# A two-block cross-attention decoder on one core: the softmax maxima split ahead of the transpose, and three helper operations moved from GpSimd to VectorE

## The chip, the cores and the metric

The kernel runs on 1 core of one Trainium2 chip. The metric is the device time of one execution in microseconds (us). The kernel before took 1972.05 us, the median of 3 runs (1968.18 to 1974.12). Engine names in the profile are PE (TensorE), DVE (VectorE), ACT (ScalarE), POOL (GpSimd) and SP (the sync engine, which issues most DMAs).

## The reference

Input x is 2 x 1024 x 256 in float32. Two decoder blocks run on it; only the self-attention of the first one is touched here. It has 16 heads of 64, no mask, and takes the layer-normed x for queries, keys and values:

```python
h = _layernorm(x, ln1_g, ln1_b)
q = (h @ wq).reshape(B, S, 16, 64)          # k and v alike
attn = jnp.einsum('bihd,bjhd->bhij', q, k) * 64 ** -0.5
attn = jax.nn.softmax(attn, axis=-1)        # 1024 x 1024 for each of 2 x 16
out = jnp.einsum('bhij,bjhd->bihd', attn, v).reshape(B, S, 1024)
x = out @ wo + bo + x
```

Behind it stand a cross-attention over 77 context rows, a gated feed-forward layer, and the second block (causal self-attention with heads of 16, cross-attention, feed-forward).

## The kernel before

The stage in question is the function `wide_attention`. It works on pairs of heads (G = 2) of one batch element: 8 pairs g by 2 batch elements b are 16 passes, `both(g, b)`. The first two and the last two passes are written out, the twelve between are a hardware loop of two passes per turn.

One pass has 16 steps, two for each unit u = 0 to 7. Step s = (h, kt) takes 512 queries (half h of the tokens) and 128 keys (tile kt). `scores` makes, for both heads, three float32r products (high and low parts of k and q) and a fourth one that adds the negated row maximum, taken from two rows of `m_rows`. ScalarE takes the exponential into one of four `p_buf` buffers. `weighted` multiplies it with the values into `out`. GpSimd adds the exponentials of a half up into `acc` (L1224, 128 x 1024 values each), and the denominators are later a product of `acc` with ones.

Between those steps PE fills three further PSUM banks (`front`) with what a later pass needs, in an order given by the table `lanes`: in each unit one to three items `("m", qt, half)`, products of q and k for the row maxima (both heads, one bank each), and then one of the projections k, q, v, the turn `t`, or the denominators `den`. An "n" item belongs to the next pass. DVE empties the banks in the same order: a maximum over 512 columns for each bank of an m item (L1136), the low parts of k and q (L1120), copies of v (L1130). `wait_free` makes PE wait until the bank it is about to fill has been emptied, by a count of emptied banks (`drained`). With three banks and two per m item, the second m item of a unit always needs a bank of the first.

When the 16 maxima of a half are there, `join` makes them one row set: DVE reduces them to `m_row` (L1156), PE turns it ("t", L939) into 8 rows of PSUM, and DVE writes from there the negated high part (L1145) and the rest (L1147) into `m_turned`. SP copies these with four DMAs (L863) into `m_rows`. The join of half 0 stands behind the last m item of unit 5, its turn in unit 6; the join of half 1 stands behind the m item of unit 1, its turn in the same unit.

GpSimd has, besides the adds, `split_w` (the low part of the next pair's weights, 128 x 512, L1193, in every second pass, behind step 13) and `normalise` (the output of the pass before times the reciprocals, 128 x 512, L1199, at steps 0 and 8). DVE has the reciprocals (L1163) in units 2, 3, 6 and 7.

Of the kernel before, what the change touches and what calls it, by code (L numbers as in the profile page):

```python
# [20 lines left out]
F32 = mybir.dt.float32  # L21
# [622 lines left out]
def wide_attention(nc, name, hT, ident, ones, w, oT, spare):  # L644
# [16 lines left out]
    CHUNKS = NT // HALF  # L661

# [123 lines left out]
    with ExitStack() as ctx:  # L786
# [22 lines left out]
        m_turned = sb("m_turned", [G * QH, 2, P], F32R)  # L809
# [13 lines left out]
        joined, m_high = sem("joined"), sem("m_high")  # L823
# [20 lines left out]
        NMAX = 2 * G  # L844

        with nc.Block() as block:
            @block.sync
            def _(sp):
# [38 lines left out]
            def _(pe):  # L887
                def wait_free(g, b, item, *made_of):

                    at = 2 * g + b if isinstance(g, int) else 2 + b  # L890
                    counts = [DRAINED[at, part, 0] for part in made_of]
                    for k in range(2 if item[0] == "m" else 1):
                        by, value = FREE[at, item, k]
                        if by == "den":
                            pe.wait_ge(den_taken, value if isinstance(g, int) else shifted(value, g, HALVES))
                        elif by == "front":
                            counts.append(value)
# [52 lines left out]
                def front_item(g, b, item):  # L950
# [3 lines left out]
                    wait_free(g, b, item)  # L954
# [9 lines left out]
                def scores(g, b, s):  # L964
                    h, kt = divmod(s, KT)
                    if s == 0:
                        if is_first(g, b):
                            pe.wait_ge(ones_set, 2)
                            pe.wait_ge(drained, drained_count(g, b, ("q", 1)))
                    if kt == 0:  # L970
                        pe.wait_ge(max_in, lin(g, b, DMA * NMAX * HALVES, DMA * NMAX * (h + 1)))
# [33 lines left out]
                def both(g, b):  # L1005
# [18 lines left out]
                    if is_last(g, b):  # L1024
                        weighted(g, b, STEPS - 2)
                        weighted(g, b, STEPS - 1)
                        wait_free(g, b, ("den", 1))
# [81 lines left out]
            def _(dve):  # L1109
                def split_h(c):  # L1110
# [12 lines left out]
                def front_item(g, b, item):  # L1123
# [16 lines left out]
                    else:  # L1140
                        if not (is_first(g, b) and item[1] == 0):
                            dve.wait_ge(max_in, lin(g, b, DMA * NMAX * HALVES, DMA * NMAX * item[1]))
                        dve.wait_ge(front_full, filled_count(g, b, item))
                        rows = fr[0:G * QH, 0:P]
                        dve.tensor_scalar(m_turned[:, 0, :], rows, -1.0, None, ALU.mult).then_inc(m_high, 1)  # L1145
                        dve.wait_ge(m_high, lin(g, b, HALVES, item[1] + 1))
                        dve.scalar_tensor_tensor(out=m_turned[:, 1, :], in0=rows, scalar=-1.0,  # L1147
                                                 in1=m_turned[:, 0, :].bitcast(F32), op0=ALU.mult,
                                                 op1=ALU.subtract).then_inc(drained, 1)

                def join(g, b, h, count):

                    if not (is_first(g, b) and h == 0):
                        dve.wait_ge(front_full, filled_count(*((g, b, ("t", 0)) if h else (*before(g, b), ("t", 1)))))
# [1059 lines left out]
```

## Time and profile before

| what | before |
|---|---|
| median of 3 runs | 1972.05 us |
| the profiled execution | 1968.18 us |
| its span, first to last instruction | 1966.3 us |
| mean granted TensorE clock | 0.96 |
| PE busy | 1784.3 us (91%) |
| DVE busy | 1143.7 us (58%) |
| POOL busy | 923.3 us (47%) |
| ACT busy | 794.2 us (40%) |

The span is shorter than the execution's own time by 1.9 us, which lies around the first and last instruction. The first self-attention goes from about 35 us to 857 us of the span. Busy times are unions over an engine's instructions; where one instruction starts before the former has ended, as PE's always do, start times tell more than durations. In the rows of a timeline the first number is the start, the second the length of the whole merged group (xN), and square brackets hold the idle time of that engine just before it and what ended it.

### The profile page before, as it was taken

To read this page: it belongs to the slowest core of one execution; us is meant where nothing else is said; L and a number is where in the kernel's file an instruction comes from. 1 tells how busy PE (TensorE), PEld (TensorE's weight loads), DVE (VectorE), ACT (ScalarE), POOL (GpSimd) and SP (SyncE) were. 2 spreads that over 40 slices of the span, in tenths; PEclk is the share of its full clock that TensorE was granted. 3 is DMA by queue.
4 is the path that set the end of the run, shared out by engine and by line. 5 is a ranking of instruction groups with operands and counts; after the bars stand their busy time and mean duration, and the time that the engine had idled before them with its cause. 6 is when DMAs were issued, how large, how long until landed. Compare 5 with 4: busy or idle time off the path is not lost. (4 is left out here: it accounts for less than half of the span.)

```text
span 1966.3 us, 29515 instructions
## 1 busy us (share of the span) xinstructions
PE 1784.3 (91%) x10124; PEld 1118.4 (57%) x10124; DVE 1143.7 (58%) x2101; ACT 794.2 (40%) x1315; POOL 923.3 (47%) x807
## 2 busy tenths in 40 slices
PE   3799999999999999979999989996899886898799
PEld 2455555555555555557555768884444435565678
DVE  4566666666666666524566343346788834686601
ACT  3244444444444444412444233221466671354340
POOL 1267777777777777840122200201356554466010
PEclk9799999999999999989999989996899988899999
DMA  1000000000000000040000010102344420000101
GB/s 54 6 4 7 4 6 3 6 3 6 3 6 3 6 3 1 1 120 25 1 1 1 1 35 22 33 12 45 69 81 82 75 40 23 9 1 1 33 15 43
DMA packets 49824, 43.69 MB, mean 22 GB/s; under 512 B 18304, under 2 KB 44444, under 8 KB 49727
## 3 DMA queue, kind: packets, MB, share of 16 engines
q1 hardware_dynamic: 45375, 35.86, 8.2%
q0 software_dynamic: 4352, 6.56, 1.6%
q8 instruction: 58, 0.95, 0.2%
q14 instruction: 39, 0.32, 0.1%
HBM read 22.84 MB, written 2.24 MB: 13 GB/s over the span
## 5 line engine op out<-in xcount | busy, mean ns | idle before, releaser
L1224 POOL TENSOR_TENSOR x<-x,sa_p_buf 128x1024 f32<-128x1024 f32 x192 | 456.2, 2376 | 149.5 <-ACT sa_p_buf L1055 139.0
L1136 DVE TENSOR_REDUCE sa_mx<-sa_front 128x1 f32<-128x512 f32 x512 | 328.8, 686 | 153.9 <-PE sa_front L934 153.2
L1055 ACT ACTIVATE sa_p_buf<-sa_score 128x512 f32<-128x512 f32 x512 | 276.0, 597 | 314.2 <-PE sa_score L984 295.2
L997 PE MATMUL sa_out<-sa_p_buf,sa_v_buf 128*64 128x512 f32 x1024 | 246.2, 602 | 0.0
L1716 POOL TENSOR_TENSOR x<-x,bias_out 128x1024 f32<-128x1024 f32 x24 | 55.7, 2350 | 267.5 <-POOLq L1901 152.0
L528 ACT ACTIVATE sa_p_buf<-sa_score 128x1024 f32<-128x1024 f32 (+1 forms) x160 | 141.1, 937 | 89.2 <-PE sa_score L476 89.1
L342 DVE TENSOR_REDUCE sa_mx<-sa_front 128x1 f32<-128x512 f32 (+1 forms) x256 | 155.9, 650 | 24.7 <-PE sa_front L283 21.8
L934 PE MATMUL sa_front<-sa_k_hi,sa_q_hi 64*128 64x512 f32 x512 | 129.6, 502 | 10.7 <-DVE sa_mx L1136 9.3
L1605 POOL TENSOR_TENSOR ca_probs<-ca_s_sb,ca_inv 128x616 f32<-128x616 f32 x64 | 77.9, 1218 | 127.4 <-DVE ca_inv L1539 127.4
L934 PEld LDWEIGHTS sa_front<-sa_k_hi,sa_q_hi 64*128 64x128 f32 x512 | 48.4, 185 | 149.2 <-issue 50.8
L997 PEld LDWEIGHTS sa_out<-sa_p_buf,sa_v_buf 128*64 128x64 f32 x1024 | 65.0, 136 | 115.4 <-issue 84.9
L1163 DVE RECIPROCAL x<-x 128x128 f32<-128x128 f32 x128 | 111.9, 918 | 29.1 <-ACT x L1068 29.1
L283 PE MATMUL sa_front<-sa_k_top,sa_q_top 59*128 59x128 f32 (+4 forms) x576 | 86.4, 367 | 40.4 <-DVE sa_mx L342 29.5
L1224 POOL TENSOR_TENSOR x<-sa_p_buf 128x1024 f32<-128x1024 f32 x32 | 75.6, 2362 | 76.4 <-ACT sa_p_buf L1055 76.4
L283 PEld LDWEIGHTS sa_front<-sa_k_top,sa_q_top 33*128 33x128 f32 (+1 forms) x576 | 53.0, 204 | 102.3 <-DVE sa_mx L342 82.9
L1734 PE MATMUL po_prod<-w_out,o 128*128 128x256 f32 x384 | 91.1, 396 | 21.2 <-PEq L415 11.6
L580 POOL TENSOR_SCALAR_AFFINE_SELECT sa_p_buf<-sa_p_buf 128x128 f32<-128x128 f32 x256 | 65.1, 292 | 96.1 <-ACT sa_p_buf L528 96.0
L980 PE MATMUL sa_score<-sa_q_hi,sa_k_hi 64*128 64x512 f32 x512 | 101.9, 394 | 0.0
L980 PE MATMUL sa_score<-sa_q_hi,sa_k_lo 64*128 64x512 f32 x512 | 101.2, 390 | 0.0
L980 PE MATMUL sa_score<-sa_q_lo,sa_k_hi 64*128 64x512 f32 x512 | 101.1, 390 | 0.0
L984 PE MATMUL sa_score<-sa_m_rows,sa_one_rows 64*128 64x512 f32 x512 | 101.0, 389 | 0.0
L1462 ACT ACTIVATE ca_turned<-ca_t_ps 128x1024 f32<-128x1024 f32 x64 | 65.5, 1023 | 77.7 <-PE ca_t_ps L1408 77.7
(188 smaller groups left out, 3332.9 us busy)
## 6 DMA issues: line engine op xcount, KB each, us to landing
x<-in_x SPq DMA_DIRECT2D x8, 512.0 KB, 7.7
sa_q_stack<-sa_hi SPq DMA_DIRECT2D x64, 64.0 KB, 2.3
sa_k_stack<-sa_hi SPq DMA_DIRECT2D x64, 64.0 KB, 2.4
sa_m_rows<-sa_m_turned SPq DMA_DIRECT2D x128, 2.0 KB
ff_w<-in_L_xattn_ff_w SPq DMA_DIRECT2D x16, 128.0 KB, 2.1
sa_k_top<-sa_hi POOLq DMA_DIRECT2D x32, 64.0 KB, 2.6
sa_q_top<-sa_hi POOLq DMA_DIRECT2D x32, 64.0 KB, 2.6
sa_q_stack<-sa_lo SPq DMA_DIRECT2D x32, 64.0 KB, 2.4
```

The lines of the kernel that those rows point to most:

```text
L283: mm = pe.matmul(bank(i, item, u)[:, c0 + lo_k:c0 + hi_k], q_top[base:base + rows_of, b, r, at], k_top[base:base + rows_of, b, r, k0 + lo_ ...
L342: dve.tensor_reduce(mx[:, b, j, place:place + 1], fr[u][:, 0:n], AX.X, ALU.max).then_inc(drained, 1)
L528: nc.scalar.activation(p_buf[:, n % NPB, 2 * r:2 * r + 2, 0:cols], score_ps[r][:, :, 0:cols], ACT.Exp, scale=SCALE).then_inc(exp_done, 1)
L934: pe.matmul(front_ps[bank(item, j)][:], q_hi[r, b, qt * P:(qt + 1) * P], k_hi[r, b, half * HALF:(half + 1) * HALF], start=True, stop=True) ...
L980: pe.matmul(score_ps[(s * G + j) % NSCORE][:], ks[r, b, keys], qs[r, b, queries], start=(part == 0), stop=False, skip_group_check=True)
L984: pe.matmul(score_ps[(s * G + j) % NSCORE][:], one_rows[r, :], m_rows[r, b, queries], start=False, stop=True, skip_group_check=True).then_ ...
L997: mm = pe.matmul(out_ps[64 * j:64 * j + 64, :], v_buf[:, b, kt, 64 * j:64 * j + 64], p_buf[:, s % NPB, j, :], start=(kt == 0), stop=(kt == ...
L1055: nc.scalar.activation(p_buf[:, s % NPB, j, :], score_ps[n % NSCORE][:], ACT.Exp, scale=SCALE).then_inc(exp_done, 1)
L1136: dve.tensor_reduce(mx[:, b, j, qt, half:half + 1], front_ps[bank(item, j)][:], AX.X, ALU.max).then_inc(drained, 1)
L1163: dve.reciprocal(recip[:, h, at], recip[:, h, at]).then_inc(inverted, 1)
L1224: nc.gpsimd.tensor_tensor(acc[:, h], prev, cur, ALU.add).then_inc(added, 1)
L1734: mm = pe.matmul(prod[i % NPROD][:, t, :], src[:, k, at:at + P], wt[:, k, :], start=(k == 0), stop=(k == KN - 1))
```

## The change

- The join has three steps now. DVE takes the larger of two maxima with a `scalar_tensor_tensor`, negates it into the high part (`tensor_scalar`), and makes the low part (`scalar_tensor_tensor`), all on 128 x 8 values in SBUF, each waiting for the one before. PE turns 16 rows at once, DVE copies them out of PSUM in one instruction, and SP moves them with two DMAs.
- `split_w` and `normalise` are on DVE, as `scalar_tensor_tensor` with a factor of 1.0. `split_w(g+1)` stands at the end of unit 6, behind the turn; `normalise` stands in unit 0 (half 0) and unit 4 (half 1) of the next pass, behind the m items.
- `wait_free` waits for each of the two banks of an m item by itself; both waits still stand ahead of the first product. The wait for `("q", 1)` at step 0 is in every pass.

```diff
@@ wide_attention
+        m_parts = sb("m_parts", [P, G, 2, QH], F32R)
-        m_turned = sb("m_turned", [G * QH, 2, P], F32R)
+        m_turned = sb("m_turned", [2 * G * QH, P], F32R)
@@ sync: maxima
                     for j in range(G):
-                        for part in range(2):
-                            row = j * dh + part
-                            sp.dma_start(m_rows[row:row + 1, b, h * HALF:(h + 1) * HALF].bitcast(F32),
-                                         m_turned[j * QH:(j + 1) * QH, part, :].bitcast(F32)).then_inc(max_in, DMA)
+                        r, row = j * 2 * QH, j * dh
+                        sp.dma_start(m_rows[row:row + 2, b, h * HALF:(h + 1) * HALF].bitcast(F32),
+                                     m_turned[r:r + 2 * QH, :].bitcast(F32)).then_inc(max_in, DMA)
@@ tensor
                 def maxima(g, b, item):
                     _, qt, half = item
-                    wait_free(g, b, item, ("q", qt // QH), ("k", half))
+                    wait_free(g, b, item, 0, ("q", qt // QH), ("k", half))
+                    wait_free(g, b, item, 1)
...
                 def turn(g, b, item):
-                    pe.wait_ge(joined, lin(g, b, HALVES, item[1] + 1))
-                    pe.transpose(front_ps[bank(item)][0:G * QH, 0:P], m_row[:].rearrange("p g t -> p (g t)"),
-                                 ident[:]).then_inc(front_full, 1)
+                    pe.wait_ge(m_step, lin(g, b, HALVES * MSTEP, MSTEP * (item[1] + 1)))
+                    parts = m_parts[:].bitcast(F32).rearrange("p g s t -> p (g s t)")
+                    pe.transpose(front_ps[bank(item)][0:2 * G * QH, 0:P], parts, ident[:]).then_inc(front_full, 1)
@@ vector
+                def split_w(g):
+                    dve.wait_ge(w_high, g + 1)
+                    dve.scalar_tensor_tensor(out=w_lo[:], in0=wqk[:], scalar=1.0, in1=w_hi[:].bitcast(F32), op0=ALU.mult,
+                                             op1=ALU.subtract).then_inc(w_split, 1)
...
-                        rows = fr[0:G * QH, 0:P]
-                        dve.tensor_scalar(m_turned[:, 0, :], rows, -1.0, None, ALU.mult).then_inc(m_high, 1)
-                        dve.wait_ge(m_high, lin(g, b, HALVES, item[1] + 1))
-                        dve.scalar_tensor_tensor(out=m_turned[:, 1, :], in0=rows, scalar=-1.0,
-                                                 in1=m_turned[:, 0, :].bitcast(F32), op0=ALU.mult,
-                                                 op1=ALU.subtract).then_inc(drained, 1)
+                        dve.tensor_copy(m_turned[:], fr[0:2 * G * QH, 0:P]).then_inc(drained, 1)
...
                     dve.wait_ge(drained, count)
-                    dve.tensor_reduce(m_row[:], mx[:, b, :, h * QH:(h + 1) * QH, :], AX.X, ALU.max).then_inc(joined, 1)
+                    dve.scalar_tensor_tensor(out=m_row[:], in0=mx[:, b, :, at, 0], scalar=LOWEST, in1=mx[:, b, :, at, 1],
+                                             op0=ALU.max, op1=ALU.max).then_inc(m_step, 1)
+                    dve.wait_ge(m_step, lin(g, b, done, MSTEP * h + 1))
+                    dve.tensor_scalar(m_parts[:, :, 0, :], m_row[:], -1.0, None, ALU.mult).then_inc(m_step, 1)
+                    dve.wait_ge(m_step, lin(g, b, done, MSTEP * h + 2))
+                    dve.scalar_tensor_tensor(out=m_parts[:, :, 1, :], in0=m_row[:], scalar=-1.0,
+                                             in1=m_parts[:, :, 0, :].bitcast(F32), op0=ALU.mult,
+                                             op1=ALU.subtract).then_inc(m_step, 1)
...
+                def normalise(g, b, h):
+                    dve.wait_ge(inverted, lin(g, b, 4 * HALVES, 4 * (h + 1)))
+                    dve.wait_ge(out_taken, lin(g, b, HALVES, h + 1))
+                    dst = out_cols(g, b, h)
+                    dve.scalar_tensor_tensor(out=dst, in0=dst, scalar=1.0, in1=recip[:, h, :], op0=ALU.mult,
+                                             op1=ALU.mult).then_inc(scaled, 1)
...
+                        if u == 0 and not is_first(g, b):
+                            normalise(*before(g, b), 0)
+                        if u == 4 and not is_first(g, b):
+                            normalise(*before(g, b), 1)
+                        if u == UNITS - 2 and splits(g, b):
+                            split_w(g + 1)
                     if is_last(g, b):
+                        normalise(g, b, 0)
                         for piece in range(4):
                             invert(g, b, 1, piece)
+                        normalise(g, b, 1)
@@ gpsimd (the same two functions, as tensor_tensor, and their calls)
-                def split_w(g):
-                def normalise(g, b, h):
-                        if s == STEPS - 3 and splits(g, b):
-                            split_w(g + 1)
```

How the change moves instructions shows in three places. The first is DVE in the loop, pass b = 0, at the join of half 0 behind unit 5. `sa_mx` are the maxima, `sa_m_row` and `sa_m_parts` the joined ones. Before:

```order
L1136 TENSOR_REDUCE sa_mx<-sa_front 128x1 [waits sa0_front_full]
L1155 REGISTER_ALU [waits sa0_front_full]
L1156 TENSOR_REDUCE sa_m_row<-sa_mx 128x8 [waits sa0_drained]
L1135 REGISTER_ALU
L1136 TENSOR_REDUCE sa_mx<-sa_front 128x1 [waits sa0_front_full]
```

The same place of DVE with the change, where the first line is the three steps' first:

```order
L1157 SCALAR_TENSOR_TENSOR sa_m_row<-sa_mx 128x8 [waits sa0_drained]
L1159 REGISTER_ALU
L1160 TENSOR_SCALAR sa_m_parts<-sa_m_row 128x2x4 [waits sa0_m_step]
L1161 REGISTER_ALU
L1162 SCALAR_TENSOR_TENSOR sa_m_parts<-sa_m_row,sa_m_parts 128x2x4 [waits sa0_m_step]
L1141 REGISTER_ALU
L1142 TENSOR_REDUCE sa_mx<-sa_front 128x1 [waits sa0_front_full]
```

One instruction became three in a row, still ahead of the maxima of unit 6. The second place is DVE a little later, units 6 and 7 of the same pass: reciprocals, the turned maxima, and the first maxima of unit 7. Before:

```order
L1163 RECIPROCAL x<-x 128x128 [waits sa0_den_taken]
L1163 RECIPROCAL x<-x 128x128
L1142 REGISTER_ALU
L1143 REGISTER_ALU [waits sa0_max_in]
L1145 TENSOR_SCALAR sa_m_turned<-sa_front 8x128 [waits sa0_front_full]
L1146 REGISTER_ALU
L1147 SCALAR_TENSOR_TENSOR sa_m_turned<-sa_front,sa_m_turned 8x128 [waits sa0_m_high]
L1135 REGISTER_ALU
L1136 TENSOR_REDUCE sa_mx<-sa_front 128x1 [waits sa0_front_full]
```

And with the change, the same place of DVE:

```order
L1171 RECIPROCAL x<-x 128x128 [waits sa0_den_taken]
L1171 RECIPROCAL x<-x 128x128
L1148 REGISTER_ALU
L1149 REGISTER_ALU [waits sa0_max_in]
L1150 CAST sa_m_turned<-sa_front 16x128 [waits sa0_front_full]
L1112 REGISTER_ALU
L1113 SCALAR_TENSOR_TENSOR sa_w_lo<-sa_wqk,sa_w_hi 128x512 [waits sa0_w_high]
L1141 REGISTER_ALU
L1142 TENSOR_REDUCE sa_mx<-sa_front 128x1 [waits sa0_front_full]
```

The turned maxima take one instruction instead of two, and the split of the weights has come in behind them, ahead of unit 7's maxima. The third place is POOL in the loop, end of pass b = 0 and start of pass b = 1; `sa_w_lo` is the split, `o` the normalised output, and the lines with `x` are adds. Before:

```order
L1193 TENSOR_TENSOR sa_w_lo<-sa_wqk,sa_w_hi 128x512 [waits sa0_w_high]
L1215 REGISTER_ALU
L1222 REGISTER_ALU [waits sa0_exp_done]
L1224 TENSOR_TENSOR x<-x,sa_p_buf 128x1024 [waits sa0_added]
L1215 REGISTER_ALU
L1222 REGISTER_ALU [waits sa0_exp_done]
L1224 TENSOR_TENSOR x<-x,sa_p_buf 128x1024 [waits sa0_added]
L1196 ISA
L1197 ISA [waits sa0_inverted]
L1199 ISA [waits sa0_out_taken]
L1199 TENSOR_TENSOR o<-o,x 128x512
```

With the change POOL has adds alone there, up to the first add of pass b = 1:

```order
L1235 TENSOR_TENSOR x<-x,sa_p_buf 128x1024 [waits sa0_added]
L1226 REGISTER_ALU
L1233 REGISTER_ALU [waits sa0_exp_done]
L1235 TENSOR_TENSOR x<-x,sa_p_buf 128x1024 [waits sa0_added]
L1226 REGISTER_ALU
L1230 ISA [waits sa0_exp_done]
L1235 TENSOR_TENSOR x<-sa_p_buf 128x1024 [waits sa0_front_full]
```

Both the split and the normalising have left POOL's queue.

## Rows read from the trace of the kernel before

**Rows 1.** Busy time by stretch: one pass; busy of each engine, then granted clock.
```profile
179.60:228.00 48.40, 48.30 (x294) 26.29 (x292) 32.48 (x53) 22.58 (x41) 35.83 (x17) 1.00 0.01 2
```

**Rows 2.** Timeline of PE's weight loads, second m item of units 6 and 7.
```profile
410.48 0.19 PEld L934 LDWEIGHTS sa_front<-sa_k_hi,sa_q_hi 64*128 64x128 f32 x2 [0.29 <-DVE sa_mx L1136]
...
415.18 0.19 PEld L934 LDWEIGHTS sa_front<-sa_k_hi,sa_q_hi 64*128 64x128 f32 x2 [0.28 <-DVE sa_mx L1136]
```

**Rows 3.** Timeline of DVE, unit 5 of one pass to unit 0 of the next.
```profile
404.36 2.57 DVE L1136 TENSOR_REDUCE sa_mx<-sa_front 128x1 f32<-128x512 f32 x4 [1.60 <-PE sa_front L934]
...
409.73 2.56 DVE L1136 TENSOR_REDUCE sa_mx<-sa_front 128x1 f32<-128x512 f32 x4 [2.60 <-PE sa_front L934]
412.21 1.75 DVE L1163 RECIPROCAL x<-x 128x128 f32<-128x128 f32 x2
413.88 0.22 DVE L1145 TENSOR_SCALAR sa_m_turned<-sa_front 8x128 fp32r<-8x128 f32 x1
...
414.44 3.84 DVE L1136 TENSOR_REDUCE sa_mx<-sa_front 128x1 f32<-128x512 f32 x6
...
425.87 0.69 DVE L1120 TENSOR_TENSOR sa_k_lo<-sa_front,sa_k_hi 128x512 fp32r<-128x512 f32 x1 [1.87 <-ACT sa_k_hi L1046]
```

**Rows 4.** Timeline of POOL in the same stretch.
```profile
406.52 4.83 POOL L1224 TENSOR_TENSOR x<-x,sa_p_buf 128x1024 f32<-128x1024 f32 x2 [2.85 <-ACT sa_p_buf L1055]
411.90 4.82 POOL L1224 TENSOR_TENSOR x<-x,sa_p_buf 128x1024 f32<-128x1024 f32 x2 [0.55 <-ACT sa_p_buf L1055]
```

**Rows 5.** Timeline of ACT, exponentials of step 13.
```profile
411.94 1.08 ACT L1055 ACTIVATE sa_p_buf<-sa_score 128x512 f32<-128x512 f32 x2 [0.19 <-PE sa_score L984]
```

**Rows 6.** Timeline of all engines, join of half 1 and its turn.
```profile
428.86 0.17 DVE L1156 TENSOR_REDUCE sa_m_row<-sa_mx 128x8 f32<-128x16 f32 x1
...
429.28 0.08 PEld L939 LDWEIGHTS sa_front<-ident,sa_m_row 128*8 128x8 f32 x1 [0.36 <-DVE sa_m_row L1156]
...
429.70 4.83 POOL L1224 TENSOR_TENSOR x<-x,sa_p_buf 128x1024 f32<-128x1024 f32 x2 [2.44 <-ACT sa_p_buf L1055]
```

**Rows 7.** Timelines of POOL and DVE in a later stage, SBUF to SBUF.
```profile
870.81 4.67 POOL L1716 TENSOR_TENSOR x<-x,bias_out 128x1024 f32<-128x1024 f32 x2
...
871.62 1.57 DVE L1789 TENSOR_SCALAR po_var_eps<-po_mean_var 128x2 f32<-128x2 f32 x1
...
873.67 2.28 DVE L1800 TENSOR_SCALAR po_normed<-x,po_mean_var,po_inverse 128x256 f32<-128x256 f32 x2
...
878.52 0.17 DVE L1789 TENSOR_SCALAR po_var_eps<-po_mean_var 128x2 f32<-128x2 f32 x1
...
1650.59 5.44 DVE L1789 TENSOR_SCALAR po_var_eps<-po_mean_var 128x2 f32<-128x2 f32 x1
...
1656.50 0.73 DVE L1800 TENSOR_SCALAR po_normed<-x,po_mean_var,po_inverse 128x256 f32<-128x256 f32 x2
```

**Rows 8.** Timeline of DVE and POOL at the stage's start, two SBUF inputs each.
```profile
35.88 1.22 DVE L1112 TENSOR_TENSOR sa_h_lo<-hT,sa_h_hi 128x1024 fp32r<-128x1024 f32 x1 [2.96 <-ACT sa_h_hi L1039]
...
38.17 1.27 POOL L1193 TENSOR_TENSOR sa_w_lo<-sa_wqk,sa_w_hi 128x512 fp32r<-128x512 f32 x1 [36.55 <-ACT sa_w_hi L1036]
39.07 1.46 DVE L1112 TENSOR_TENSOR sa_h_lo<-hT,sa_h_hi 128x1024 fp32r<-128x1024 f32 x1 [1.97 <-ACT sa_h_hi L1039]
...
39.50 0.80 PE L915 MATMUL sa_front<-sa_h_hi,sa_w_hi 128*128 128x512 f32 x1 [5.84 <-POOL sa_w_lo L1193]
```

**Rows 9.** Groups by form: a 128 x 512 difference of two SBUF operands on DVE.
```profile
L1972 DVE TENSOR_TENSOR ff_w_lo<-ff_w,ff_w_hi 128x512 fp32r<-128x512 f32 x8 | 5.5, 682 | 5.8 <-ACT ff_w_hi L1946 5.8
```

**Rows 10.** Timeline of PE, denominators behind the last pass.
```profile
849.39 1.97 PE L946 MATMUL sa_front<-x,ones 128*64 128x512 f32 x4 [5.09 <-POOL x L1224]
```

**Rows 11.** Timeline of PE, the v item of units 4 and 7, first pass.
```profile
106.33 3.68 PE L925 MATMUL sa_front<-sa_wv,hT 128*128 128x128 f32 x16 [1.38 <-DVE sa_mx L1136]
...
126.23 2.05 PE L925 MATMUL sa_front<-sa_wv,hT 128*128 128x128 f32 x16
```

**Rows 12.** Busy time by stretch around the first of them, last but two the clock.
```profile
106.00:109.00 3.00, 2.67 (x13) 0.58 0.00 0
```

More of the change, by code:

```diff
@@ L661, in wide_attention @@
     CHUNKS = NT // HALF
+    LOWEST = -3.0e38
     lanes = {
@@ L822, in wide_attention @@
         max_in = sem("max_in")
-        joined, m_high = sem("joined"), sem("m_high")
+        m_step = sem("m_step")
         score_full = sem("score_full")
@@ L843, in wide_attention @@
         NPROJ = 4
-        NMAX = 2 * G
+        MSTEP = 3
         with nc.Block() as block:
@@ L887, in _, with wait_free @@
             def _(pe):
-                def wait_free(g, b, item, *made_of):
+                def wait_free(g, b, item, k, *made_of):
                     at = 2 * g + b if isinstance(g, int) else 2 + b
+                    by, value = FREE[at, item, k]
                     counts = [DRAINED[at, part, 0] for part in made_of]
[L892 to L897, printed above, removed]
+                    if by == "den":
+                        pe.wait_ge(den_taken, value if isinstance(g, int) else shifted(value, g, HALVES))
+                    elif by == "front":
+                        counts.append(value)
                     if counts:
@@ L953, in front_item @@
                         return
-                    wait_free(g, b, item)
+                    wait_free(g, b, item, 0)
                     if item[0] in ("q", "k"):
@@ L1141, in front_item @@
                         if not (is_first(g, b) and item[1] == 0):
-                            dve.wait_ge(max_in, lin(g, b, DMA * NMAX * HALVES, DMA * NMAX * item[1]))
+                            dve.wait_ge(max_in, lin(g, b, DMA * G * HALVES, DMA * G * item[1]))
                         dve.wait_ge(front_full, filled_count(g, b, item))
-                        rows = fr[0:G * QH, 0:P]
-                        dve.tensor_scalar(m_turned[:, 0, :], rows, -1.0, None, ALU.mult).then_inc(m_high, 1)
-                        dve.wait_ge(m_high, lin(g, b, HALVES, item[1] + 1))
-                        dve.scalar_tensor_tensor(out=m_turned[:, 1, :], in0=rows, scalar=-1.0,
-                                                 in1=m_turned[:, 0, :].bitcast(F32), op0=ALU.mult,
-                                                 op1=ALU.subtract).then_inc(drained, 1)
+                        dve.tensor_copy(m_turned[:], fr[0:2 * G * QH, 0:P]).then_inc(drained, 1)
                 def join(g, b, h, count):
-                    if not (is_first(g, b) and h == 0):
-                        dve.wait_ge(front_full, filled_count(*((g, b, ("t", 0)) if h else (*before(g, b), ("t", 1)))))
+                    at = slice(h * QH, (h + 1) * QH)
+                    done = HALVES * MSTEP
                     dve.wait_ge(drained, count)
-                    dve.tensor_reduce(m_row[:], mx[:, b, :, h * QH:(h + 1) * QH, :], AX.X, ALU.max).then_inc(joined, 1)
+                    dve.scalar_tensor_tensor(out=m_row[:], in0=mx[:, b, :, at, 0], scalar=LOWEST, in1=mx[:, b, :, at, 1],
[6 more added lines that the diff above has]
+                                             op1=ALU.subtract).then_inc(m_step, 1)
                 def invert(g, b, h, piece):
@@ L1211, in both @@
                         if kt == 0:
-                            if not is_first(g, b):
-                                normalise(*before(g, b), h)
                             continue
@@ L1224, in both @@
                         nc.gpsimd.tensor_tensor(acc[:, h], prev, cur, ALU.add).then_inc(added, 1)
-                        if s == STEPS - 3 and splits(g, b):
-                            split_w(g + 1)
-                    if is_last(g, b):
-                        normalise(g, b, 0)
-                        normalise(g, b, 1)
                 walk(pool, nothing, both)
```

14 lines of the change are left out of this document (4 added, 10 removed).

## The prediction

> **What bounds the kernel now.** I began with the busy time by stretch. One pass of the first self-attention lasts 48.40 us, PE is busy for 48.30 of them at the full granted clock, DVE for 32.48 and POOL for 35.83 [rows 1]. So what is taken from POOL or DVE in a pass gives nothing by itself, and what makes PE wait is lost whole. Next I read where PE has no slack against DVE. The weight load of the second m item of a unit ends an idle piece that a maximum of DVE closed, in unit 6 and in unit 7 [rows 2]: it needs the bank that the first maximum of the unit empties. That maximum starts at 409.73 in unit 6 and at 414.44 in unit 7, takes about 0.69, and PE follows some 0.06 later [rows 2, 3]. Whatever delays one of these two first maxima delays PE by the same amount. Then I looked at what stands ahead of them on DVE with the change, and at what POOL does at that moment. POOL runs two adds from 406.52 to 411.35 and two more from 411.90 on [rows 4]; the join of half 0 comes at 406.97, behind the four maxima that start at 404.36 [rows 3], in the middle of the first add. Last I looked for DVE instructions that meet a POOL instruction, since three of the moved ones work from SBUF to SBUF.
>
> **What a DVE instruction pays beside POOL.** A `tensor_scalar` on 128 x 2 values takes 0.17 us when POOL is idle. One that starts at 871.62, with POOL in the first of two equal instructions (870.81 to 875.48, so the first ends near 873.15), takes 1.57 and ends at 873.19. The pair that starts at 873.67 takes 2.28 instead of 0.73. Another takes 5.44: it was passed over more than once [rows 7]. So such an instruction stands still until POOL's current one is over, and has then only some 0.03 to 0.04 left of its 0.17; the other 0.14 pass while it is held. With two SBUF inputs the trace has one meeting: the difference on 128 x 1024 takes 1.22 alone and 1.46 when it starts at 39.07 beside a POOL instruction that ends at 39.44 [rows 8]. If it is held until then, and 0.14 of it pass meanwhile, it loses 39.44 - 39.07 - 0.14 = 0.23; the row shows 0.24. If the two merely shared, at half speed each, it would lose about half of that, 0.12.
>
> The Trainium skill says the same of both kinds (SBUF — State Buffer, § Who interferes with whom): a DVE instruction in a two-port mode, or one with two SBUF inputs against a GpSimd instruction that reads SBUF, fully blocks until the other is done, whoever is first. By that rule the trace agrees with its 1.57 and 1.46, and the sum is the one below; were the two-input kind free, it would be that of the second case under the rivals. That it speaks against this change is why I give it weight: the three join steps and what left POOL are all of these kinds.
>
> **Join of half 0 (unit 5).** One reduction of one input becomes three instructions, of which the first and third read two SBUF inputs and the second is a `tensor_scalar`. The first asks at 406.97 and is held until the first add ends, 406.52 + 4.83 / 2 = 408.93; it ends near 408.96. The second asks at 408.99 and would need SBUF at 409.13, when the next add has begun; it is held to 411.35 and ends at 411.38. The third runs from 411.41 to 411.58, since POOL's next add comes at 411.90 [rows 4]. The first maximum of unit 6 starts at 411.61 instead of 409.73, so PE loses 1.88 us. There are 15 such joins (passes 1 to 15 prepare the next one): 28.2 us. Bounds: nothing, if the join gets through by 409.73, and 15 x 4.3 if it is held for one more add. I take 1.88, the place where the rows put it.
>
> **Split of the weights (unit 6, every second pass, 7 times).** Two instructions between 413.88 and 414.44 become one; the nearest row is L1145 with 0.22 [rows 3]. Behind it comes the split, 0.68 by the same shape on DVE [rows 9]. All of unit 6 being 1.88 late, the copy ends at 415.98 and the split asks at 416.01. Step 13's exponentials, which end at 413.02 [rows 5], are as late as PE, 414.90, and POOL starts its add 0.15 behind that as it does now, so it is busy from about 415.05 to 417.46. The split is held until then and ends at 417.46 + 0.68 - 0.14 = 418.00. Unit 7's first maximum would start at 414.44 + 1.88 = 416.32 and starts at 418.03: 1.71 us, 7 times, 12.0 us. Bounds: 0.40 without a block (0.22 + 0.03 + 0.68 + 0.03 less the 0.56 there now), 2.8 in all, and 2.8 each with a whole add ahead, 19.6. I take 1.71.
>
> **Join of half 1 (unit 1).** Here POOL is idle until 429.70 [rows 6]. The three steps take 3 x 0.17 and two gaps of 0.03, to 429.43 instead of 429.03, and the turn's load, now at 429.28, comes at about 429.49: 0.2 us in 14 passes, 2.8 us (bounds 0 and 5.6, since the load was nearly due anyway).
>
> **The clock.** The first pass shows what a gap can cost: after idle 1.38 the product of v takes 3.68 instead of 2.05 us, at a granted clock of 0.58 in that stretch, so part of it ran at 1.2 GHz [rows 11, 12]. There will be 15 + 7 = 22 new gaps of 1.7 to 1.9. Each may cost nothing or 1.63, in sum 0 to 36 us; I take one in four, 9 us.
>
> **Gains.** At the start PE waited 5.84 for POOL's split, which ran 1.27 from 38.17 [rows 8]; on DVE it takes 0.68, PE starts 0.6 earlier. At the end of the last pass PE waited 5.09 for POOL's last add [rows 10]. POOL loses one `normalise` there, 1.27 by the POOL row of that shape [rows 8], but two of 0.68 on DVE now compete with its adds: I take 0, bounds -1.3 and +0.1. The very last one is 0.6 shorter on DVE. Sum 1.2 us. `normalise` within a pass stands where DVE idles 1.87 before 425.87 [rows 3], so 0.68 is hidden; held by a whole add it would cost 2.4 + 0.68 - 1.87 = 1.2. I take 0.
>
> **At nothing**: the second wait of an m item and the wait at step 0 (both for counts reached earlier, or the same last count as now, and PE's issue runs ahead; bound 0.05 us for each of 192 in the loop, 10 us); two DMAs instead of four (their rows are wanted some 5 us later); 16 turned rows instead of 8, hidden by the same 128 columns.
>
> **Sum.** 28.2 + 12.0 + 2.8 + 9 - 1.2 = 50.8 us. On the profiled execution's 1968.2 us that is 2019.0. The median of the runs before is 3.9 above that execution; I forecast 2022 us, 2.5% slower.
>
> **Rivals.**
> *Two-input instructions are not held by POOL* (only the `tensor_scalar` is). For it: one meeting alone bears on them, and it shows 0.24 us; against it: that 0.24 is what a full block gives. Then the join's second step is held from 407.14 to 408.93, the third ends at 409.16, before 409.73, and costs nothing. What is left is 2.8 + 2.8 - 0.6 - 1.3 - 0.6 = +3.1: 1971.3 on the profiled execution, 1975 us.
> *The same, but the `tensor_scalar` is passed over at 408.93*, as the one of 5.44 us was [rows 7]: +1.9 in 15 joins, 28.5 more, 2004 us, or 2010 with some clock loss.
> *POOL's relief decides, and the kernel is faster.* The mechanism is the end of the stage: the last add comes 1.27 earlier, PE's denominators still find the full clock (1.97 us at present [rows 10], and about half of that then), the last `normalise` saves 0.6 and the start 0.6: -3.5, and if both 0.2 and 0.40 us terms are hidden, 1968.5 us. It decides only if no moved instruction is held at all, and even so it gives less than 0.3%; to beat that the passes themselves would have to get shorter, of which the 48.30 of 48.40 [rows 1] says no.
> *It is worse*: a join held for one more add in each pass, or the clock falling in most gaps: 2050 to 2075 us.
>
> **How the numbers follow.** A measurement of this kernel can tell about 0.3% (6 us) from no change. Full block as summed: 0.66, by itself 1998 to 2052 us. Not held: 0.13. Passed over: 0.07. Relief decides: 0.08, of which 0.05 reach beyond 0.3%. Worse: 0.06. The time is that of the first case. The range goes from 1974, which takes in the upper part of the not-held case, to 2052. Faster than 0.3%: 0.05. Within: 0.13 + 0.03 = 0.16. Slower: 0.79.
>
> **What would show it.** The lengths of the three join steps in unit 5: the first some 2.0 us and the second 2.4 us, or all three 0.17. The split of the weights at 2 us, or at 0.7. PE's idle time before the second m item of unit 6, 1.9 us, put down to a maximum of DVE; a pass of some 50.5 us with b = 1 and 52.2 with b = 0, besides the clock. The turn of half 1 0.2 later behind its step. Half-clock stretches inside the loop, of which there is none now. If the passes stay at 48.4 to 48.8 us, the block of two-input instructions is the step that failed.

## The result, and the profile after

| what | before | after |
|---|---|---|
| median of four runs each | 1970.12 us | 2005.49 us |
| lowest and highest | 1966.87 to 1974.12 us | 2004.56 to 2005.80 us |
| the profiled execution | 1968.18 us | 2007.0 us |
| its span | 1966.3 us | 2005.3 us |
| PE busy | 1784.3 us | 1788.9 us |
| DVE busy | 1143.7 us | 1238.4 us |
| POOL busy | 923.3 us | 874.5 us |

The change makes the kernel slower: ratio 1.0178, 95% interval 1.0156 to 1.0199. PE has the same work and 39 us more of span. Behind this stage every kernel here runs the same code, and yet that part takes from 1098.7 us (mean granted clock 0.95) to 1112.2 us (0.94) in the profiled executions, so effects of a few us are read from the passes and not from whole times. DVE's busy time grew by 95 us, about twice the 49 that POOL lost; much of it is time in which an instruction stood still.

Busy time by stretch, two neighbouring passes of the changed kernel, b = 0 and then b = 1 (length, busy of PE, weight loads, DVE, ACT, POOL, then the granted clock, DMA share, GB/s):

```profile
184.33:236.19 51.86, 48.78 (x293) 26.43 (x291) 39.54 (x58) 22.57 (x41) 33.26 (x14) 1.00 0.01 1
236.19:286.45 50.26, 48.60 (x292) 26.45 (x290) 37.60 (x57) 22.06 (x40) 33.26 (x14) 1.00 0.03 9
```

Against 48.40 us [rows 1] a pass lost 3.46 or 1.86 us, and the granted clock is the full one in both. POOL is busy less than before and DVE more. Neither of them is the bound; PE's busy time stays at 48.6 to 48.8 (48.3 before) while the pass grows, so PE waits. Where, the timeline of its weight loads shows, at the second m item of units 6 and 7 in a pass with b = 0:

```profile
427.61 0.19 PEld L935 LDWEIGHTS sa_front<-sa_k_hi,sa_q_hi 64*128 64x128 f32 x2 [1.86 <-DVE sa_mx L1142]
...
433.91 0.19 PEld L935 LDWEIGHTS sa_front<-sa_k_hi,sa_q_hi 64*128 64x128 f32 x2 [1.85 <-DVE sa_mx L1142]
```

Both idle pieces were 0.28 to 0.29 us [rows 2]: 1.57 us more at each. And this is what DVE does ahead of them, in its timeline:

```profile
419.93 2.57 DVE L1142 TENSOR_REDUCE sa_mx<-sa_front 128x1 f32<-128x512 f32 x4 [1.60 <-PE sa_front L935]
422.54 1.95 DVE L1157 SCALAR_TENSOR_TENSOR sa_m_row<-sa_mx 128x8 f32<-128x8 f32 x1
424.52 0.17 DVE L1160 TENSOR_SCALAR sa_m_parts<-sa_m_row 128x8 fp32r<-128x8 f32 x1
424.73 2.22 DVE L1162 SCALAR_TENSOR_TENSOR sa_m_parts<-sa_m_row,sa_m_parts 128x8 fp32r<-128x8 f32 x1
426.88 2.56 DVE L1142 TENSOR_REDUCE sa_mx<-sa_front 128x1 f32<-128x512 f32 x4
429.35 1.75 DVE L1171 RECIPROCAL x<-x 128x128 f32<-128x128 f32 x2
431.02 0.21 DVE L1150 CAST sa_m_turned<-sa_front 16x128 fp32r<-16x128 f32 x1
431.17 2.09 DVE L1113 SCALAR_TENSOR_TENSOR sa_w_lo<-sa_wqk,sa_w_hi 128x512 fp32r<-128x512 f32 x1
433.18 3.84 DVE L1142 TENSOR_REDUCE sa_mx<-sa_front 128x1 f32<-128x512 f32 x6
```

The timeline of POOL in the same stretch (the second line is the second add of the pair):

```profile
422.10 4.83 POOL L1235 TENSOR_TENSOR x<-x,sa_p_buf 128x1024 f32<-128x1024 f32 x2 [2.84 <-ACT sa_p_buf L1056]
...
424.54 2.38 POOL L1235 TENSOR_TENSOR x<-x,sa_p_buf 128x1024 f32<-128x1024 f32 x1
...
430.33 2.38 POOL L1235 TENSOR_TENSOR x<-x,sa_p_buf 128x1024 f32<-128x1024 f32 x1 [0.50 <-ACT sa_p_buf L1056]
```

Steps 1 and 3 work on eight values a partition and take 1.95 and 2.22 us: each ends within 0.05 us of the end of one of POOL's two adds. The split starts inside the add of 430.33 and ends at 433.26, some 0.55 behind that add. In half 1, where POOL stands idle, the same three steps are short, and the turn's load (PEld) follows them:

```profile
447.60 0.17 DVE L1157 SCALAR_TENSOR_TENSOR sa_m_row<-sa_mx 128x8 f32<-128x8 f32 x1
447.80 0.17 DVE L1160 TENSOR_SCALAR sa_m_parts<-sa_m_row 128x8 fp32r<-128x8 f32 x1
448.00 0.17 DVE L1162 SCALAR_TENSOR_TENSOR sa_m_parts<-sa_m_row,sa_m_parts 128x8 fp32r<-128x8 f32 x1
...
448.22 0.09 PEld L941 LDWEIGHTS sa_front<-ident,sa_m_parts 128*16 128x16 f32 x1 [0.57 <-DVE sa_m_parts L1162]
448.31 0.19 PEld L915 LDWEIGHTS sa_front<-sa_h_hi,sa_w_hi 128*128 128x128 f32 x1
```

**The account.** Passes 1 to 14 together take 714.6 us instead of 678.4, by the starts of their first scores: +36.2. Of that the join of half 0 is 14 x 1.57 = 22.0, the six splits in those passes 6 x 1.57 = 9.4, and the join of half 1 14 x 0.30 = 4.2; together 35.6. In the passes that are written out (0, 1, 14 and 15), though not in the loop, most units take 0.06 us more (1.34 instead of 1.28 between the starts of a unit's two score steps), some 0.4 a pass; every kernel made from the changed one shows that, the two made from the kernel before (experiments seven and eight) do not, so it comes with the extra waits of PE or with something else that is common to the former. This closes the sum for passes 1 to 14 (36.4). The first pass is 3.2 longer, the last 0.4, and the start is 0.6 shorter.

The first pass is a case of its own. Its unit 6 loses 0.65 us and not 1.57, and ahead of the second m item of unit 7, where the split is held for most of 2.59 us, PE idles 2.00 us (timeline of PE, then the stretch behind it: length, PE busy, granted clock):

```profile
125.66 0.65 PE L935 MATMUL sa_front<-sa_k_hi,sa_q_hi 64*128 64x512 f32 x2 [2.00 <-DVE sa_mx L1142]
```

```profile
125.90:129.30 3.40, 3.40 (x16) 0.50 0.00 0
```

Right behind that idle piece the granted clock is 0.50 (1.2 GHz). Before, the one stretch of 0.50 in the first pass lay at 106.5 to 109.9 [rows 11, 12], behind idle 1.38; it is absent now, so the two cancel in the sum. Experiments three and four have idle 2.02 in the same place and a stretch of 0.50 that begins within 0.8 us behind it; the nine other profiled kernels have neither.

At the end of the stage PE waits for POOL's last add 4.56 us instead of 5.09 [rows 10]:

```profile
888.05 1.98 PE L947 MATMUL sa_front<-x,ones 128*64 128x512 f32 x4 [4.56 <-POOL x L1235]
```

### The profile page after: what moved, and what is told of

It reads as the page before. It is cut to its first block and busy times, and to the rows that moved or that the text cites. A ratio compares the mean times of both kernels' runs of the same rounds, so it can differ in the third digit from the quotient of the medians.

```text
span 2005.3 us, 29769 instructions
## 1 busy us (share of the span) xinstructions
PE 1788.9 (89%) x10124; PEld 1121.9 (56%) x10124; DVE 1238.4 (62%) x2173; ACT 794.2 (40%) x1315; POOL 874.5 (44%) x767
```

## The experiments

Two theories went into them. *Theory H*: the moved DVE instructions are held until POOL's running add is over, and PE loses what comes out beyond the room that DVE has there. *Theory N*: the loss comes from the number and amount of what DVE now does, or from PE's and SP's part in the change. Ratios are to the kernel before, run beside each kernel; times are medians. "Unit 6" is the extra idle of PE there in a pass, read from the starts of the scores.

**One: the split of the loop back on POOL.**

```diff
@@ vector
-                        if u == UNITS - 2 and splits(g, b):
-                            split_w(g + 1)
@@ gpsimd, behind the add
+                        if s == STEPS - 3 and splits(g, b):
+                            split_w(g + 1)
```

> The changed kernel with the split of the weights inside the loop back on POOL (the first one, ahead of the loop, stays on DVE). Theory H (a DVE instruction that reads two SBUF operands is held until POOL's running add has ended, and PE then waits for the maxima behind it): the seven passes with b = 0 lose only the 1.57 us at unit 6 and no longer the 1.57 us at unit 7, so 7 x 1.57 = 11 us less than the changed kernel: 2005.5 - 11 = 1994.5 us, 1.012 of the kernel before; the window of a b = 0 pass falls from 51.9 to 50.3 us. Theory N (the loss comes from the amount of work that went to DVE, wherever it stands): DVE loses 2.1 us of work in every other pass and keeps the normalise and the longer join, so the passes shrink by less than half of that: 2000 to 2004 us.

Measured: 1992.5 us, ratio 1.0122 (1.0085 to 1.0160). All passes of the loop take 50.3 us. As H has it: the split cost 1.57 us in every second pass of the changed kernel.

**Two: the old join, turn and transfers, all else as changed.**

```diff
@@ join
-                    dve.scalar_tensor_tensor(out=m_row[:], in0=mx[:, b, :, at, 0], scalar=LOWEST, in1=mx[:, b, :, at, 1],
-                                             op0=ALU.max, op1=ALU.max).then_inc(m_step, 1)
...
+                    dve.tensor_reduce(m_row[:], mx[:, b, :, h * QH:(h + 1) * QH, :], AX.X, ALU.max).then_inc(joined, 1)
```

> The changed kernel with the join of one instruction, the turn of 8 rows, the two evictions and the four transfers of the kernel before; both splits of the weights and all normalising stay on DVE. Theory H: unit 6 is back at 1.28 us between its two score steps and the chain of half 1 at its old length, so 15 x (1.57 + 0.30) = 28 us less: 2005.5 - 28 = 1977.5 us (1.004 of the kernel before); what stays is 7 x 1.57 = 11 us for the splits, less the 1 to 2 us won at the start and the end, and the windows read 48.4 (b = 1) and 50.0 (b = 0). Theory N (number of DVE instructions, and PE's or SP's part in the change): PE's waits and the queue change too, so a part would come back from them, but nothing ties it to unit 6; with three instructions of 0.17 us less in two halves, 16 passes, 2 x 16 x 0.4 = 13 us at most: 1992 us or above.

Measured: 1970.9 us, ratio 0.9999 (0.9982 to 1.0017). The 28 us of the join are gone, as H has it, and N's 1992 is far off. But my expectation missed by 7 us, and on the side of H: the splits, which stand where they stood, should have kept 11 us. The timelines of DVE and of POOL show why they did not:

```profile
414.84 0.67 DVE L1113 SCALAR_TENSOR_TENSOR sa_w_lo<-sa_wqk,sa_w_hi 128x512 fp32r<-128x512 f32 x1
```

```profile
414.84 2.93 POOL L1233 TENSOR_TENSOR x<-x,sa_p_buf 128x1024 f32<-128x1024 f32 x1
```

Without the join's delay the split comes to its place at the very moment at which POOL starts an add, and is not held at all; here the add pays, 2.93 instead of 2.38 us, and nobody waits for it. What the split still costs is 0.48 us in every second pass, somewhat less than its own length. So 1.57 us was the price of the split behind a late join, not of the split. The Trainium skill has such a rule (SBUF — State Buffer, § Who interferes with whom): whoever issues first has the shared ports for the whole instruction, and the other blocks. The trace agrees that one of the two runs unhindered and the other pays some 0.55 us, most of the first one's length; which of them was first it cannot show, as both start at 414.84.

**Three: normalising back on POOL.** The edit moves `normalise` and its calls to where they stood before.

> The changed kernel with all normalising back on POOL. Theory H: the two normalise instructions of a pass ran where POOL was idle and PE did not wait behind them, so nothing in the passes changes: 2005.5 us within 2, +0.5 us at the end of the stage where POOL's queue gets the last one again. Theory N (DVE's load decides): 1.4 us of DVE work leaves each pass, up to 15 x 1.4 = 21 us: 1985 to 2000 us.

Measured: 2003.0 us, ratio 1.0171 (1.0142 to 1.0200), passes of 51.9 and 50.3. Although 1.4 us of DVE's work left each pass, nothing was won: the amount of work on DVE is not what costs.

**Four: only step 1 of the join as a reduction.**

```diff
-                    dve.scalar_tensor_tensor(out=m_row[:], in0=mx[:, b, :, at, 0], scalar=LOWEST, in1=mx[:, b, :, at, 1],
-                                             op0=ALU.max, op1=ALU.max).then_inc(m_step, 1)
+                    dve.tensor_reduce(m_row[:], mx[:, b, :, at, :], AX.X, ALU.max).then_inc(m_step, 1)
```

> The changed kernel with step 1 of the join alone turned back into a tensor_reduce (one SBUF operand); the number of instructions and their order stay. Theory H in its strong form (only instructions with two SBUF operands are held): step 1 takes 0.2 us at 422.5, step 2 0.17 us, and step 3 is held only to the end of the same POOL add at 424.5 us, 2.4 us earlier than now (426.9); the second maxima item of unit 6 is then not late, and 15 x 1.57 = 23 us go: 1982 us. Theory H with tensor_scalar held too: step 2 is held to 424.5, and if step 3 then misses the gap of 0.08 us before POOL's next add it is held to 426.9: nothing is won, 2005 us; if step 3 makes the gap, 1982 us as above. Theory N: same count of instructions, so within 2 us of 2005.5.

Measured: 1973.5 us, ratio 1.0035 (1.0017 to 1.0053). Timeline of DVE, then of POOL:

```profile
412.99 0.17 DVE L1157 TENSOR_REDUCE sa_m_row<-sa_mx 128x8 f32<-128x16 f32 x1
413.19 1.76 DVE L1159 TENSOR_SCALAR sa_m_parts<-sa_m_row 128x8 fp32r<-128x8 f32 x1
414.99 0.17 DVE L1161 SCALAR_TENSOR_TENSOR sa_m_parts<-sa_m_row,sa_m_parts 128x8 fp32r<-128x8 f32 x1
415.76 2.57 DVE L1142 TENSOR_REDUCE sa_mx<-sa_front 128x1 f32<-128x512 f32 x4 [0.61 <-PE sa_front L935]
...
420.06 0.77 DVE L1113 SCALAR_TENSOR_TENSOR sa_w_lo<-sa_wqk,sa_w_hi 128x512 fp32r<-128x512 f32 x1
```

```profile
412.55 4.86 POOL L1234 TENSOR_TENSOR x<-x,sa_p_buf 128x1024 f32<-128x1024 f32 x2 [2.85 <-ACT sa_p_buf L1056]
```

This is the row-by-row test. The reduction is not held beside the running add; the `tensor_scalar` behind it is (1.76 us, so H in its strong form is wrong); and step 3 gets through in the gap between the two adds. Only one add is waited for instead of two, 2.2 us in all, which is inside DVE's room, and unit 6 loses nothing. The same number of instructions in the same order, and by the ratios 28 us less. In the loop the split is hardly held (0.77, for 0.69 alone) and costs 0.29 us, which is why the time is below the 1982 us expected; in the first pass it is held as in the changed kernel (2.60), and that pass stays 3.2 us longer than before.

**Five: the split at the end of unit 7, still on DVE.**

```diff
-                        if u == UNITS - 2 and splits(g, b):
+                        if u == UNITS - 1 and splits(g, b):
```

> The changed kernel with the split of the weights inside the loop moved on DVE from the end of unit 6 to the end of unit 7, behind the copy of v (where DVE idles 0.9 us and POOL has no add to do). Theory H: the split is not held there (0.7 us) and delays nothing, the 1.57 us at unit 7 of the seven b = 0 passes go and those at unit 6 stay: 2005.5 - 11 = 1994.5 us, the same as with the split on POOL (1992.5 measured). Theory N (the amount of work on DVE counts, not its place): DVE does exactly the same instructions, so 2005 us.

Measured: 1996.8 us, ratio 1.0138 (1.0114 to 1.0162). The same instructions, by the ratios 8 us less. But it is held there too; I had overlooked POOL's last add of the pass. DVE, POOL and PE's weight load:

```profile
434.30 1.54 DVE L1113 SCALAR_TENSOR_TENSOR sa_w_lo<-sa_wqk,sa_w_hi 128x512 fp32r<-128x512 f32 x1
```

```profile
430.50 4.79 POOL L1235 TENSOR_TENSOR x<-x,sa_p_buf 128x1024 f32<-128x1024 f32 x2 [1.05 <-ACT sa_p_buf L1056]
```

```profile
436.49 0.19 PEld L935 LDWEIGHTS sa_front<-sa_k_hi,sa_q_hi 64*128 64x128 f32 x2 [0.71 <-DVE sa_mx L1142]
```

The split with its hold takes 1.54 us, DVE idled there for 0.94 in the changed kernel, and PE loses 0.42 (0.71 less 0.29), 3 us in seven passes.

**Six: POOL's adds in halves.** Shorter adds, same sums, in the changed kernel.

```diff
-                        nc.gpsimd.tensor_tensor(acc[:, h], prev, cur, ALU.add).then_inc(added, 1)
+                        for j in range(G):
+                            half_add = nc.gpsimd.tensor_tensor(acc[:, h, j], prev[:, j], cur[:, j], ALU.add)
+                        half_add.then_inc(added, 1)
```

> The changed kernel with each of POOL's adds of 1024 columns as two adds of 512; every sum is the same. Theory H: a held DVE instruction now waits for the end of an add of 1.2 us at most, so of the 4.4 us of the join of half 0 about half goes; at most 2.2 to 2.5 us of join against 2.8 us of room before the second maxima item is late, so the loss at unit 6 (1.57 us) is 0 to 0.2 us, and that of the split (held 1.2 us at most, with no delay handed on from the join) 0 to 0.5 us: 1970 to 1980 us. If the length of POOL's add has nothing to do with it (theory N): 2005 us, or more, since POOL gets 14 more instructions a pass.

Measured: 1975.5 us, ratio 1.0027 (1.0013 to 1.0041). Nothing of DVE's or PE's program was touched, and POOL got more instructions:

```profile
408.50 0.87 DVE L1157 SCALAR_TENSOR_TENSOR sa_m_row<-sa_mx 128x8 f32<-128x8 f32 x1
409.40 1.20 DVE L1160 TENSOR_SCALAR sa_m_parts<-sa_m_row 128x8 fp32r<-128x8 f32 x1
410.63 0.17 DVE L1162 SCALAR_TENSOR_TENSOR sa_m_parts<-sa_m_row,sa_m_parts 128x8 fp32r<-128x8 f32 x1
411.26 2.56 DVE L1142 TENSOR_REDUCE sa_mx<-sa_front 128x1 f32<-128x512 f32 x4 [0.46 <-PE sa_front L935]
```

The join takes 2.3 us instead of 4.4, unit 6 loses nothing, the split costs 0.43; only the 0.30 of half 1 stays in full. It follows that what the join pays is the rest of POOL's current instruction, and that a shorter instruction leaves less of it.

**Seven: one two-operand instruction in the kernel before.**

```diff
-                    dve.tensor_reduce(m_row[:], mx[:, b, :, h * QH:(h + 1) * QH, :], AX.X, ALU.max).then_inc(joined, 1)
+                    at = slice(h * QH, (h + 1) * QH)
+                    for n in range(1):
+                        ins = dve.scalar_tensor_tensor(out=m_row[:], in0=mx[:, b, :, at, 0], scalar=-3.0e38,
+                                                       in1=mx[:, b, :, at, 1], op0=ALU.max, op1=ALU.max)
+                    ins.then_inc(joined, 1)
```

> The kernel before with its join written as one instruction with two SBUF operands (step 1 of the changed join) in place of the tensor_reduce; nothing else differs. Theory H: in half 0 it is held 1.9 to 2.0 us until POOL's add ends, and that is less than the 2.6 us that DVE idles there (the 2.77 us between the due start of the join and the point from which the second maxima item is late), so no pass grows: ratio 1.000. A theory in which each held instruction costs what it is held: 15 x 1.8 = 27 us, ratio 1.014.

Measured: 1967.9 us, ratio 0.9987 (0.9971 to 1.0003). The hold is there (timeline of DVE) and costs nothing:

```profile
404.78 1.97 DVE L1158 SCALAR_TENSOR_TENSOR sa_m_row<-sa_mx 128x8 f32<-128x8 f32 x1
407.54 2.57 DVE L1136 TENSOR_REDUCE sa_mx<-sa_front 128x1 f32<-128x512 f32 x4 [0.80 <-PE sa_front L934]
```

The reduction's 0.17 became 1.97 and DVE's idle time behind it 0.80 instead of 2.60 [rows 3].

**Eight: the same instruction three times, each waiting for the one before.** The join of the kernel before gets two more instructions, as the changed one has, and nothing else of the change.

> The kernel before with its join written as that same two-operand instruction three times over, each waiting for the one before it, all with the same result; turn, evictions, transfers, splits and normalising are those of the kernel before, so that of the whole change only the wait on POOL is added. Theory H, as the rows of the changed kernel read: the first is held 1.95 us, the second slips into the gap between POOL's two adds, the third is held 2.2 us; together 4.35 us against a room of 2.77 us, so unit 6 loses 1.57 us in 15 passes, and the chain of half 1 grows by two instructions of 0.2 us: 15 x 1.57 + 15 x 0.4 = 29.6 us, ratio 1.015, and the passes read 50.4 us. If the second does not slip in (it has two SBUF operands, where the tensor_scalar had one), it is held through a whole add and the third follows in the next gap: 4.5 us, and the same 1.6 to 1.7 us. If the third misses that gap too, 6.9 us: 4.1 us a pass, ratio 1.034.

Measured: 1998.9 us, ratio 1.0137 (1.0102 to 1.0172), passes of 50.3. DVE and then PE's weight load:

```profile
416.96 1.95 DVE L1160 SCALAR_TENSOR_TENSOR sa_m_row<-sa_mx 128x8 f32<-128x8 f32 x1
418.95 0.17 DVE L1160 SCALAR_TENSOR_TENSOR sa_m_row<-sa_mx 128x8 f32<-128x8 f32 x1
419.15 2.23 DVE L1160 SCALAR_TENSOR_TENSOR sa_m_row<-sa_mx 128x8 f32<-128x8 f32 x1
```

```profile
422.04 0.19 PEld L934 LDWEIGHTS sa_front<-sa_k_hi,sa_q_hi 64*128 64x128 f32 x2 [1.86 <-DVE sa_mx L1136]
```

The second takes 0.17, the third 2.23, and PE's idle piece is again 1.86. The loss of unit 6 is reproduced in full in a kernel that has none of the rest of the change, and the 0.30 of half 1 with it (passes of 50.30 us, 50.27 in the changed kernel): the 16 turned rows, the two transfers and PE's waits take no share of it in the loop. That it is the hold and not the number of instructions, which this kernel raises too, is shown by experiments four and six, where the number stays and the loss goes.

**Nine and ten: what is left of the change without its held parts.** The old join with the loop's split on POOL; the first split and all normalising stay on DVE. And on top of it the last three adds of the last pass on DVE, while POOL leaves them out:

```diff
@@ vector, last pass, behind normalise(g, b, 0)
+                        for s in range(STEPS - 3, STEPS):
+                            dve.wait_ge(exp_done, lin(g, b, TILES, (s + 1) * G))
+                            dve.wait_ge(added, lin(g, b, NADD, sums(s) - 1))
+                            dve.tensor_tensor(acc[:, 1], acc[:, 1], p_buf[:, s % NPB], ALU.add).then_inc(added, 1)
```

> The parts of the change that were not held, by theory H: the join, turn and transfers of the kernel before; inside the loop the split on POOL; on DVE only the first split, ahead of the loop, and all normalising. The passes should be those of the kernel before (48.4 us each), and what remains are the 0.6 us at the start and 0.7 us at the end: 1.3 us less than the kernel before, ratio 0.999, which is at the edge of what can be told. Theory N (normalising on DVE costs): above the kernel before by up to 15 x 0.5 us, ratio 1.004.

> The kernel of the run e6_old_join_pool_split with the last three of POOL's adds of the last pass on DVE, which idles there 12.5 us while PE waits for POOL's last add. Both have two SBUF operands, but by then they follow each other anyway. An add of 1024 columns should take DVE 1.3 us (0.69 for 512) against POOL's 2.4: 3 x 1.1 = 3.3 us earlier denominators, so 3.3 us less than e6_old_join_pool_split, ratio 0.9975 to the kernel before. If the output stage's weights (its load ends PE's next wait) are not released by the denominators, nothing is won: ratio 0.999.

Measured: 1966.1 us, ratio 0.9976 (0.9961 to 0.9990), and 1964.1 us, ratio 0.9966 (0.9954 to 0.9979). Both intervals lie below 1, by little. The first gains more than its work accounts for (passes 1 to 14 take 678.9 us, 678.4 before; the 0.999 expected is the upper end of its interval). In its profiled execution the stage ends 3.3 us earlier, and 3.0 of them are won by the start of the second pass, and the granted clock differs there: it is 0.50 from 49.8 to 66.9 and full from there to 845.1, where before it was 0.50 from 51.9 to 72.3 and once more from 106.5 to 109.9. The profiled execution of experiment seven lacks that second stretch as well and ends the stage 2.2 us earlier, with no work moved. So these 3 us of a profile are not evidence for the change, and how much of the 4.7 us between the medians is due to it is not shown. Denominators in the first (timeline of PE):

```profile
846.62 1.98 PE L947 MATMUL sa_front<-x,ones 128*64 128x512 f32 x4 [4.63 <-POOL x L1235]
```

And in the second, the adds on DVE and the denominators on PE:

```profile
839.16 3.88 DVE L1206 TENSOR_TENSOR x<-x,sa_p_buf 128x1024 f32<-128x1024 f32 x3 [2.36 <-POOL x L1239]
```

```profile
843.19 1.08 PE L947 MATMUL sa_front<-x,ones 128*64 128x512 f32 x4 [1.14 <-DVE x L1206]
```

The three adds take DVE 3.88 us (POOL needs 2.38 for one), the denominators come 3.4 us earlier, and behind the shorter wait they take 0.9 less, at a granted clock of 1.00 instead of 0.50; the next stage's first product starts at 853.20 instead of 857.58. By the medians 2 us remain, by the intervals the two cannot be told apart.

## Why the prediction held, and which terms were off

The forecast was slower, 2022 us in a range of 1974 to 2052; measured were 2005.5. The mechanism was the right one; the sum, 50.8 us, stands against 39.0 us of span, and the other 5 us are how the medians lie to the two profiled executions (3.9 above it before, in the three runs that the forecast went by, and 1.5 below it after). By its own sum the forecast was 2022.9. The number alone would not have decided: the rival in which the `tensor_scalar` is passed over was put at 2004 or 2010 us, nearer to 2005.5 than the forecast. The rows decide. By its own steps:

- *Held by POOL's current instruction.* Right for all three kinds of instruction: 1.95 and 2.22 (two operands), 1.76 (`tensor_scalar`, fourth experiment), 2.09 (the split). The half-0 join starts 0.44 behind POOL's first add, as worked out from [rows 3, 4] (0.45).
- *Join of half 0, 1.88 a pass.* Measured 1.57 in 14 joins and 0.65 in the first, so 22.6 us instead of 28.2. The failed piece is which step waits for the second add. I let step 2 be passed over because it would need SBUF 0.14 us after its start; in fact it starts at 424.52, 0.02 ahead of the add of 424.54, and gets through. Step 3 is then the held one and ends with the add, where I had it run 0.2 us behind. Experiments four, six and eight each show an instruction of 0.17 that starts 0.02 ahead of an add and is not held; the next one, which starts 0.19 behind the add here and 0.18 behind it in eight, is.
- *Split, 1.71.* Measured 1.57, 11 us instead of 12.0. The size was near. How much hangs on where the split meets the add I had not seen: 0.29 in experiment four, in the same place behind the same evictions.
- *Join of half 1, 0.2.* Measured 0.30, 4.2 us instead of 2.8. The 0.1 more sits behind the turn. The first load of the next item starts 0.09 behind the turn's (448.22 and 448.31), where the two had started together at 429.28. The 16 rows are not the reason: in experiment eight, with 8 rows, the two start at 441.04 and 441.12 and the loss is 0.30 as well. What is stays open; the delayed turn is common to both.
- *Clock, 9 us.* Wrong for the loop: nothing. From 129.3 to 887.0 the granted clock is the full one, through some twenty gaps of 1.86 us. The price of a gap in the first pass [rows 11, 12] was no measure for gaps in the loop. This is the largest miss of the sum. Of all the new gaps the one in the first pass (2.00) alone has a stretch of 0.50 right behind it; what sets it apart from the others no run here tells.
- *Gains, 1.2.* The start came 0.6 earlier. At the end PE waited 0.5 less for POOL's last add, which I had at nothing.
- *At nothing:* in the loop the extra waits and the two transfers did not show; in the four written-out passes some 0.4 us each did, most likely of the waits. The normalising was hidden, as the third experiment says.
- *The rivals.* "Not held" falls by the first and third steps, "passed over" by the lone 0.17 of step 2. POOL's relief is worth the 0.5 us at the end of the stage, and no share of a pass.

The passes were to take 50.5 and 52.2 us; they take 50.3 and 51.9, and the idle piece put down to a maximum of DVE is the 1.86 (1.9) that was named.

What stays open: what of POOL's add holds DVE, its reads or its writes, since no run had POOL do only one of them; and what makes the granted clock differ between executions of the same work, which is where most of the ninth experiment's gain in its profile lies.

## What to carry to other kernels

Before work is moved from POOL to DVE, or a reduction is split into several SBUF-to-SBUF instructions, look in the timeline at which POOL instruction runs at that moment. A tiny DVE instruction that is of a held kind costs the rest of POOL's, and in a chain each step can hit the next one, so compare the sum of the holds with DVE's idle time there: one was free, two cost 1.57 us a pass. What helped here were a form that isn't held (the reduction), another place, or shorter instructions on POOL.

## What the hardware showed

- A gap of 0.08 us between two of POOL's adds was enough for a DVE instruction of 0.17 to pass, in four kernels; each time it started 0.02 us ahead of the second add.
- The hold works both ways: an add that started together with DVE's split took 2.93 us instead of 2.38, and the split its usual 0.67.
- A held instruction had only 0.03 us of its 0.17 left when it was released, and the split 0.55 of its 0.69, as the rows of before had suggested.
- PE's gaps of 1.86 us in each pass left the granted clock at its full level for 758 us (129.3 to 887.0), while behind the gap of 2.00 to 2.02 us in the first pass it was 0.50 in all three kernels that had one.
